# A macaron block with gated delta attention on 8 cores: the same operations, issued in another order

### What does this kernel compute?

```python
x = x + 0.5 * ffn(layernorm(x))        # f1: gated hidden layer 128->512, two GELU layers 512->512, back to 128
x = x + attn(layernorm(x))             # "n": gated delta rule, 8 heads of 128, then an MLP ("m") 128->512->128
x = x + 0.5 * ffn(layernorm(x))        # f2: the same weights as f1

def step(S, inp):                      # the recurrence inside attn, over the 512 tokens, for each head
    q_t, k_t, v_t, a_t, b_t = inp
    kS = jnp.einsum('bhk,bhkv->bhv', k_t, S)
    bk = (b_t[..., None] * k_t)[..., :, None]
    S = a_t[..., None, None] * (S - bk * kS[..., None, :]) + bk * v_t[..., None, :]
    o = jnp.einsum('bhk,bhkv->bhv', q_t, S)
    return (S, o)
# q, k = l2norm(silu(n @ Wq)), l2norm(silu(n @ Wk)); v = silu(n @ Wv); alpha, beta = sigmoid(n @ Wa), sigmoid(n @ Wb)
```

### Which lines change?

The call lists of GpSimd, VectorE (`dve`), ScalarE (`act`) and TensorE (`pe`) are reordered. No function, no wait, no tile and no shape changes. The core of the diff, for both inversions and joins:

```diff
@@ -399,11 +399,12 @@
-            inverse("f1", 0), inverse("f1", 1), inverse("n", 0), invert(0), scaled_k(0), scaled_v(0), scaled_k(1), scaled_v(1)
-            scaled_q(1), invert(1), scaled_k(2), split_low("w12", 0), split_low("w12", 1), residual(0), inverse("m", 0)
-            split_low("h1", 0), split_low("h1", 1), scaled_v(2), split_low("h1", 2), split_low("h1", 3), scaled_v(3), scaled_q(2)
-            scaled_q(3), split_low("h2", 0), split_low("h2", 1), split_low("h2", 2), split_low("h2", 3), inverse("f2", 0)
-            hidden_low(0, 0, 1, 2, 3), residual(1), inverse("m", 1), inverse("f2", 1), hidden_low(1, 0, 1, 2, 3)
+            inverse("f1", 0), inverse("f1", 1), inverse("n", 0), scaled_k(0), scaled_k(1), invert(0), scaled_v(0)
+            scaled_k(2), scaled_v(1), scaled_q(1), invert(1), scaled_v(2), scaled_q(2), split_low("w12", 0)
+            split_low("w12", 1), inverse("m", 0), split_low("h1", 0), scaled_v(3), split_low("h1", 1), scaled_q(3)
+            split_low("h1", 2), split_low("h1", 3), residual(0), split_low("h2", 0), inverse("f2", 0)
+            split_low("h2", 1), split_low("h2", 2), hidden_low(0, 0, 1, 2, 3), split_low("h2", 3), residual(1)
+            inverse("m", 1), inverse("f2", 1), hidden_low(1, 0, 1, 2, 3)
@@ -726,21 +727,23 @@
...
-            carry(0), decayed_k(0), decayed_k(1), sub_blocks(0), result("f1", 1), n_moments(1), inverse("n", 1), n_rows(1)
-            n0_rows(1), squares("Q", 0), squares("Q", 1), norms("Q", 0), inverted(0), squares("K", 2), squares("K", 3, 0)
-            gates_abs(1), unit_newton(0), unit_q(0), unit_q(1), gates_log(1), whole_block(0), squares("K", 3, 1), norms("K", 1)
-            joined(0, 0), decayed_q(0, 0), joined(0, 1), cumulated(1), joined(0, 2), carry(1), joined(0, 3), new_state(0)
-            decayed_k(2), decayed_k(3, 0), decayed_q(0, 1), decayed_q(1, 0), decayed_k(3, 1), rhs(1, 0), sub_blocks(1)
-            decayed_q(1, 1), squares("Q", 2), squares("Q", 3), rhs(1, 1), norms("Q", 1), unit_newton(1), attended(0), unit_q(2)
-            unit_q(3), new_state(1, 0), inverted(1), new_state(1, 1), attended(1), m_moments(0), decayed_q(2, 0), m_rows(0)
-            whole_block(1), decayed_q(2, 1), decayed_q(3, 0), joined(1, 0), decayed_q(3, 1), joined(1, 1), joined(1, 2)
-            joined(1, 3), m_result(0), f2_moments(0), rhs(2), f2_rows(0), new_state(2, 0), input_low(0), rhs(3, 0)
-            new_state(2, 1), gating("f2", 0, 0), attended(2), rhs(3, 1), gating("f2", 0, 1, 2, 3), attended(3), gelu_low(0, 0)
...
+            norms("K", 0), gates_log(0), cumulated(0), decayed_k(0), decayed_k(1), sub_blocks(0), result("f1", 1)
+            n_moments(1), inverse("n", 1), n_rows(1), squares("Q", 0), squares("Q", 1), inverted(0), norms("Q", 0)
+            gates_abs(1), unit_newton(0), whole_block(0), unit_q(0), gates_log(1), joined(0, 0), squares("K", 2)
+            squares("K", 3, 0), squares("K", 3, 1), joined(0, 1), norms("K", 1), decayed_q(0, 0), joined(0, 2)
+            unit_q(1), cumulated(1), joined(0, 3), new_state(0), n0_rows(1), decayed_k(2), decayed_k(3, 0)
+            decayed_q(0, 1), carry(0), decayed_q(1, 0), carry(1), decayed_k(3, 1), rhs(1, 0), decayed_q(1, 1)
+            sub_blocks(1), squares("Q", 2), squares("Q", 3), rhs(1, 1), norms("Q", 1), attended(0), unit_newton(1)
+            new_state(1, 0), unit_q(2), new_state(1, 1), inverted(1), attended(1), unit_q(3), decayed_q(2, 0)
+            whole_block(1), joined(1, 0), joined(1, 1), joined(1, 2), decayed_q(2, 1), decayed_q(3, 0), joined(1, 3)
+            m_moments(0), rhs(2), m_rows(0), decayed_q(3, 1), new_state(2, 0), rhs(3, 0), new_state(2, 1), m_result(0)
+            f2_moments(0), rhs(3, 1), f2_rows(0), attended(2), input_low(0), gating("f2", 0, 0)
...
@@ -918,22 +921,24 @@
...
-            proj_silu("V", 1), n_T(1), proj_silu("K", 2), proj_silu("K", 3, 0), negated(0), proj_silu("K", 3, 1), n_exps(1)
-            n_log(1), turned("TK", 2, 0), turned("TQ", 0, 0), turned("TK", 2, 1), placed(0, 0), joined(0, 0), placed(0, 1)
-            n_log_k(1), turned("TK", 3, 0), placed(0, 2, 3), joined(0, 1), grown(2), grown(3, 0), exps(1), joined(0, 2), decays(2)
-            joined(0, 3), decays(3, 0), grown(3, 1), turned("TK", 3, 1), decays(3, 1), turned("TQ", 0, 1), solved(0)
-            turned("TQ", 1), diagonals(2), diagonals(3), proj_silu("Q", 2), solved(1, 0), outputs(0, 0), proj_silu("Q", 3)
-            split_high("w12", 0), split_high("w12", 1), proj_silu("V", 2, 0), outputs(0, 1), solved(1, 1), outputs(1)
-            turned("TQ", 2), split_high("h1", 0), split_high("h1", 1), split_high("h1", 2), split_high("h1", 3)
-            split_high("h2", 0), split_high("h2", 1), split_high("h2", 2), split_high("h2", 3), negated(1), turned("TQ", 3)
-            proj_silu("V", 2, 1), proj_silu("V", 3), placed(1, 0, 1), joined(1, 0), placed(1, 2, 3), m_input(0), joined(1, 1)
-            m_gelus(0, 0, 1, 2), joined(1, 2), m_gelus(0, 3), joined(1, 3), solved(2), input_T("f2", 0), outputs(2, 0)
...
+            proj_silu("Q", 0), proj_silu("Q", 1), proj_silu("V", 0), n_T(1), proj_silu("V", 1), proj_silu("K", 2)
+            proj_silu("K", 3, 0), proj_silu("K", 3, 1), negated(0), n_exps(1), turned("TK", 2, 0), n_log(1)
+            joined(0, 0), turned("TK", 2, 1), placed(0, 0), placed(0, 1), turned("TK", 3, 0), joined(0, 1)
+            turned("TQ", 0, 0), placed(0, 2, 3), n_log_k(1), grown(2), joined(0, 2), grown(3, 0), decays(2)
+            joined(0, 3), grown(3, 1), decays(3, 0), solved(0), decays(3, 1), turned("TK", 3, 1), turned("TQ", 0, 1)
+            turned("TQ", 1), exps(1), diagonals(2), diagonals(3), proj_silu("Q", 2), proj_silu("Q", 3), outputs(0, 0)
+            outputs(0, 1), split_high("w12", 0), solved(1, 0), solved(1, 1), split_high("w12", 1), outputs(1)
+            turned("TQ", 2), proj_silu("V", 2, 0), negated(1), turned("TQ", 3), split_high("h1", 0)
+            split_high("h1", 1), proj_silu("V", 2, 1), joined(1, 0), placed(1, 0, 1), joined(1, 1), proj_silu("V", 3)
+            placed(1, 2, 3), joined(1, 2), split_high("h1", 2), joined(1, 3), solved(2), m_input(0)
+            split_high("h1", 3), outputs(2, 0), m_gelus(0, 0, 1, 2), m_gelus(0, 3), outputs(2, 1), split_high("h2", 0)
+            solved(3, 0), input_T("f2", 0), split_high("h2", 1), split_high("h2", 2), solved(3, 1), silu("f2", 0, 0)
...
@@ -1239,29 +1244,30 @@
...
-            step("V", 1), gates_T(1), gates_logits(1), step("K", 2), step("K", 3, 0), sub_join(0, 0), step("K", 3, 1)
-            sub_join(0, 1), step("TK", 2, 0), step("TQ", 0, 0), step("TK", 2, 1), step("TK", 3, 0), join(0, 0), step("KQ", 0, 0)
-            step("G", 2, 0), join(0, 1), step("G", 2, 1), gates_sums(1), step("G", 3, 0), join(0, 2), masked(2), masked(3, 0)
-            join(0, 3), step("G", 3, 1), step("TK", 3, 1), masked(3, 1), step("TQ", 0, 1), solve(0), output(0, 0), step("TQ", 1)
-            update(0), step("KK", 2), step("KK", 3, 0), step("KQ", 0, 1), step("KQ", 1, 0), step("KK", 3, 1), state_keys(1, 0)
-            step("Q", 2, 0), step("KQ", 1, 1), solve(1, 0), step("Q", 2, 1), step("Q", 3), update(1, 0), state_keys(1, 1)
-            step("V", 2, 0), output(0, 1), solve(1, 1), attend(0), update(1, 1), state_queries(1), output(1), step("TQ", 2)
-            attend(1), step("KQ", 2, 0), sub_join(1, 0), step("TQ", 3), step("V", 2, 1), step("V", 3, 0), sub_join(1, 1)
-            step("V", 3, 1), step("KQ", 2, 1), step("KQ", 3, 0), join(1, 0), step("KQ", 3, 1), join(1, 1), m_T(0)
-            m_way_up(0, 0, 1, 2), join(1, 2), m_way_up(0, 3), m_way_down(0, 0, 1, 2), join(1, 3), m_way_down(0, 3), state_keys(2)
-            state_queries(2, 0), solve(2), update(2, 0), input_T("f2", 0), output(2, 0), update(2, 1), state_keys(3, 0)
...
+            slots("f1", 1, 10, 20), step("Q", 0), step("Q", 1), step("V", 0), step("V", 1), gates_T(1)
+            gates_logits(1), step("K", 2), step("K", 3, 0), step("K", 3, 1), sub_join(0, 0), sub_join(0, 1)
+            step("TK", 2, 0), join(0, 0), step("TK", 2, 1), step("G", 2, 0), step("TK", 3, 0), join(0, 1)
+            step("TQ", 0, 0), step("G", 2, 1), gates_sums(1), step("KQ", 0, 0), join(0, 2), step("G", 3, 0), masked(2)
+            join(0, 3), masked(3, 0), step("G", 3, 1), step("TK", 3, 1), solve(0), masked(3, 1), step("TQ", 0, 1)
+            update(0), step("TQ", 1), step("KK", 2), step("KK", 3, 0), step("KQ", 0, 1), step("KQ", 1, 0)
+            step("KK", 3, 1), state_keys(1, 0), step("KQ", 1, 1), step("Q", 2, 0), state_keys(1, 1), step("Q", 2, 1)
+            step("Q", 3), output(0, 0), output(0, 1), attend(0), solve(1, 0), solve(1, 1), state_queries(1)
+            update(1, 0), update(1, 1), step("V", 2, 0), output(1), step("TQ", 2), attend(1), step("KQ", 2, 0)
+            sub_join(1, 0), step("TQ", 3), sub_join(1, 1), step("V", 2, 1), join(1, 0), step("KQ", 2, 1), join(1, 1)
```

(62 more changed lines are left out.)

### What does the profiler show before the change?

One profiled execution on the slowest core, in us unless ns is written; L12 is line 12 of the kernel. 1 busy time (PEld: TensorE's weight loads), 2 busy tenths in 40 slices (PEclk: granted clock), 3 DMA queues, 4 the chain that ended last, 5 costly groups with the idle time before them and its releaser, 6 DMA issues.

```text
span 238.3 us, 5214 instructions; the slowest of 8 cores (226.7 to 238.3 us)
## 1 busy us (share of the span) xinstructions
PE 206.4 (87%) x2106; PEld 179.2 (75%) x2106; DVE 116.2 (49%) x333; ACT 125.2 (53%) x249; POOL 67.9 (29%) x118
## 2 busy tenths in 40 slices
PE   4599999997998427997998897399899999998795
PEld 4488876896973124996995796368799999998795
DVE  3331036600559997651078998806354560524420
ACT  2043256988956304999628519147705244536641
POOL 4000020000067920000004788739940130310400
PEclk9999999999999955899999999769999999999999
DMA  6979200000000000000000000000000000000000
GB/s 130 291 185 314 76 0 1 0 4 0 0 0 0 1 3 3 3 4 3 0 3 0 0 1 0 3 6 3 3 0 1 3 0 3 0 3 22 0 3 22
DMA packets 3127, 6.51 MB, mean 27 GB/s; under 512 B 544, under 2 KB 1824, under 8 KB 2848
## 3 DMA queue, kind: packets, MB, share of 16 engines
q1 hardware_dynamic: 2256, 5.65, 8.1%
q10 hardware_dynamic: 848, 0.54, 0.9%
HBM read 5.92 MB, written 0.26 MB: 26 GB/s over the span
## 4 chain that ended last, share of the span: by engine, by line
PE 66%; ACT 11%; issue 8%; DVE 6%; POOL 5%; DMA 4%; ACTq 0%; DVEq 0%; POOLq 0%
PE bank L1002 12%; PE bank L1054 8%; PE bank L1080 5%; PE bank L977 4%; PE bank L958 4%; DMA cols<-in_cols 4%; PE bank L960 4%; PE bank L959 4%; PE bank L1011 2%; POOL T L376 2%; POOL P L373 2%; PE bank L1108 2%; PE bank L1197 2%; ACT MT L826 2%; PE bank L1078 2%
## 5 line engine op out<-in xcount | busy, mean ns | idle before, releaser
L1002 PE MATMUL bank<-V,h 128*128 128x256 f32 x128 | 29.0, 380 | 0.0
L1002 PEld LDWEIGHTS bank<-V,h 128*128 128x128 f32 x128 | 24.0, 190 | 4.2 <-DVE V L476 0.7
L1054 PE MATMUL bank<-wqkv,nT 128*128 128x512 f32 x48 | 25.4, 654 | 1.5 <-DVE MT L603 1.3
L958 PE MATMUL bank<-l_hi,h_hi 128*128 128x256 f32 x64 | 18.9, 295 | 1.2 <-POOL l_lo L388 1.2
L373 POOL TENSOR_TENSOR P<-A,T 128x15 f32<-128x15 f32 (+7 forms) x30 | 9.1, 303 | 34.0 <-DVE A L629 31.8
L960 PE MATMUL bank<-l_hi,h_lo 128*128 128x256 f32 x64 | 18.1, 283 | 0.0
L959 PE MATMUL bank<-l_lo,h_hi 128*128 128x256 f32 x64 | 18.1, 283 | 0.0
L1108 PE MATMUL bank<-Dm,LT 32*32 32x32 f32 x256 | 3.9, 222 | 14.6 <-issue 11.6
L1054 PEld LDWEIGHTS bank<-wqkv,nT 128*128 128x128 f32 x48 | 8.9, 207 | 9.7 <-issue 5.8
L1108 PEld LDWEIGHTS bank<-Dm,LT 32*32 32x32 f32 x256 | 3.5, 134 | 15.7 <-issue 15.7
L345 POOL TENSOR_TENSOR QT<-QT,oT 128x1024 f32<-128x1024 f32 x1 | 2.4, 2361 | 43.0 <-PE bank L1080 43.0
(11 more groups left out here) (207 smaller groups left out, 533.8 us busy)
## 6 DMA issues: line engine op xcount, KB each, us to landing
h<-in_h SPq DMA_DIRECT2D x2, 1024.0 KB, 11.7
wqkv<-in_wqkv SPq DMA_DIRECT2D x3, 512.0 KB, 19.7
w<-in_w SPq DMA_DIRECT2D x1, 512.0 KB, 5.9
wo<-in_wo SPq DMA_DIRECT2D x1, 512.0 KB, 20.3
wm<-in_wm SPq DMA_DIRECT2D x2, 256.0 KB, 19.2
w<-in_w ACTq DMA_DIRECT2D x1, 256.0 KB, 12.0
out_x<-xin SPq DMA_DIRECT2D x2, 128.0 KB, 1.8
xin<-in_x ACTq DMA_DIRECT2D x1, 128.0 KB, 3.2
```

The source lines that it names most:

```text
L958: pe.matmul(out, w_hi, x_hi, start=start, stop=False)
L1002: last = pe.matmul(out, w[:, k, col], hidden(n, a, layer - 1)[:, k, :], start=(k == 0), stop=(k == KB - 1))
L1054: pe.matmul(out[:, :], nT[:, C * c:C * c + C], wqkv[:, x, 512 * g:512 * g + 512], start=True, stop=True).then_inc(FULL[kind], 1)
```

### How long did it take before?

| what | value |
|---|---|
| time, median of 3 runs | 235.2 us (234.58 to 236.76) |
| profiled execution: span of the slowest core (core 4) | 238.3 us |
| profiled execution: spans of the other seven cores | 226.7 to 233.8 us |
| TensorE matmul busy | 206.4 us (87%) |
| ScalarE busy | 125.2 us (53%) |
| VectorE busy | 116.2 us (49%) |
| GpSimd busy | 67.9 us (29%) |

### Faster or slower?

New time over old: 0.947, so faster.

| | kernel before | kernel after |
|---|---|---|
| time, median | 234.89 us (4 runs) | 225.16 us (4 runs) |
| ratio after to before | | 0.947, 95% interval 0.938 to 0.956 |
| profiled execution: span of the slowest core | 238.3 us (core 4) | 230.9 us (core 1) |
| profiled execution: the other seven cores | 226.7 to 233.8 us | 215.0 to 225.1 us |

The kernel is faster by 5.3%; 224.2 us had been forecast. The profiled execution after was the longest of the four, 232.6 us, through its slowest core: its median core took 217.0 us, that of the other three 215.8 to 219.1 us.

What follows compares the result with a forecast made beforehand. TensorE was taken to bound the kernel, waiting behind the two 16x16 inversions. 8 us at the first and 2.5 plus 2.5 us at the second make 13, less about 2 leaves 11: 224.2 us, range 217.5 to 231.0.

Steps and rivals of the forecast that it cites:

- The first sub_join about 5 us earlier: First inversion's end: scalings moved and inverted(0) ahead of norms let the blocks start at about 77.5 us, sub_join about 5 us earlier.
- 3 us more from a better clock and a shorter chain in the first joins: First joins: chunk squares and Newton steps no longer all precede them, clock falls less; 3 us, most of 0.34 x 10.99 us.
- 2.5 us from the pair of operations: Second inversion: GpSimd waits for V rather than scaling, so the pair of 3.26 us falls well under 1 us; 2.5 us.
- 2.5 us from less idle time and a better clock: Second inversion: less TensorE idle and a better clock give about 2.5 us; 0.17 x 14.45 us bounds the clock's part.
- 2 us lost because the MLP no longer fills the second joins: Second joins: MLP and part of the projections no longer fill the gaps; a loss of about 2 us.
- The feared delay of the second inversion by `scaled_v(1)`: Slower case: late scaled_v(1) delays rhs(1, 0) and second inversion about 12 us against 8 gained; 239 us, slower 0.05.

### Why was the prediction right, and where its terms missed?

**The main cause, shown.** At both inversions the way from the end of GpSimd's 16x16 inversion to TensorE's first small product (the sub_join, which joins the inverted blocks) was held up by VectorE operations that stood still beside GpSimd's long operations. With only VectorE's and GpSimd's order changed there, and TensorE's and ScalarE's lists as before, the kernel took 226.2 us against 235.9 us (ratio 0.973), and the sum of its stages fell by 8.8 us, 5.5 of them before the first sub_join and 3.0 before the second. With the same places put back in the changed kernel the sum rose by 8.7 us and the time went back to 233.1 us (ratio 0.993). The whole change takes 11.9 us from that sum, so about three quarters are the work of these two engines, and about 3.1 us that of the rest of the change: TensorE's and ScalarE's new lists and the calls of VectorE and GpSimd that were moved elsewhere. The spans of the single cores, over all executions, agree: the median core took 230.0 us before, 221.2 with the two engines' part alone, 217.6 after the whole change and 227.5 with that part put back. The time itself, which is that of the slowest core, splits less sharply: 2.7% of the 5.3%.

**The first sub_join about 5 us earlier: right.** The forecast was that three operations of norms, 1.7 to 1.8 us each beside a scaling and about 0.2 us without, would leave the path. The stretch fell from 18.2 to 11.9 us, 6.3 us. With the four scalings and the old place of norms put back in the changed kernel it was 17.4 us, with the scalings alone 13.5, with norms alone 12.5. The Trainium skill ("SBUF — State Buffer", section "SBUF: two separate sides") says that VectorE and GpSimd share a pair of SBUF ports as an exclusive lock: of a GpSimd instruction and a VectorE one in a 2-port mode, or one with two SBUF inputs where the GpSimd instruction reads SBUF, the one that starts first has the pair for the whole instruction and the other is blocked. The traces agree: an operation on 32 columns with two SBUF inputs ended 0.05 us after the 1.90 us scaling it stood beside.

**3 us more from a better clock and a shorter chain in the first joins: wrong.** This is the term that failed. The first joins took 21.0 to 23.6 us before (median 22.2) and 19.7 to 27.7 us after (median 23.7). The granted clock over them, 0.79 to 0.92 before, was 1.00 on core 0 after, and 0.69 to 0.78 on the other seven. The windows of core 0 and then of core 1 of the kernel after, in the 8 us ahead of the first sub_join and over the joins (span, then busy us of TensorE, its weight loads, VectorE, ScalarE, GpSimd, granted clock):

```profile
68.40:76.40 8.00, 7.35 (x21) 3.13 (x21) 7.91 (x24) 4.72 (x9) 4.68 (x12) 1.00 0.01 2
76.40:96.10 19.70, 16.25 (x504) 14.65 (x503) 14.82 (x50) 16.84 (x32) 0.00 (x0) 1.00 0.01 4
```

```profile
71.90:79.90 8.00, 7.35 (x22) 3.17 (x21) 7.92 (x24) 4.74 (x9) 4.65 (x12) 1.00 0.01 2
79.90:104.70 24.80, 21.84 (x504) 19.81 (x503) 14.80 (x50) 16.82 (x32) 0.00 (x0) 0.72 0.01 3
```

The same work, 7.35 us busy of 8 at full clock ahead of it, and 5.1 us between them behind it. Before the change part of the low clock fell into the wait ahead of the sub_join, where TensorE had little to do (0.71 to 0.89 in those 8 us, about 1.1 us busy) and it cost little. The forecast multiplied busy time by the missing clock and took the dip to go with the wait. What the wait alone does shows in the version with only VectorE's and GpSimd's part, in which it is gone too; these are its core 0 and its core 1 over the first joins:

```profile
76.30:97.40 21.10, 17.60 (x506) 15.22 (x507) 14.75 (x51) 17.49 (x37) 2.77 (x2) 1.00 0.01 3
```

```profile
78.40:101.70 23.30, 18.95 (x506) 15.95 (x506) 14.90 (x51) 17.37 (x36) 2.73 (x2) 0.93 0.02 4
```

There the clock did get better, 1.00 on three cores and 0.93 on five, though the joins did not get shorter (21.1 us on the three, 23.1 to 23.6 on the five). So the clock of 0.69 to 0.78 came with the rest of the change, the new lists of TensorE and ScalarE and the other moved calls of VectorE, not with the end of the wait alone. With all of it and the clock at 1.00, on core 0, the first joins take 19.7 us, 1.4 us less than without the rest at 1.00 (one projection fewer lies in this stretch); at the median the low clock takes 4.0 us. Which of the moved calls lowers it was not tried.

**At the second inversion 2.5 us from the pair of operations: right; 2.5 us from less idle time and a better clock: right in sum.** The pair that writes the diagonal blocks fell from 3.26 to 0.61 us, and the stretch to the second sub_join from 39.4 to 34.1 us, 5.3 us. Part of it is that the state's update no longer stands between `inverted` and the value that the sub_join waits for; before, TensorE sat 2.96 us behind that value. With the two engines' order alone the stretch was 36.4 us. The remaining 2.3 us came only with the rest of the change; on one core of the version without them TensorE had 1.98 us of waits in this stretch, and in the changed kernel 0.2 us.

**2 us lost because the MLP no longer fills the second joins: about 1.6 us were lost, and a better clock gave them back.** The second joins fell from 21.6 to 16.3 us and the tail rose by the same 5.3 us, from 60.3 to 65.6. But before, only two of the eight cores had a clock of 1.00 in the second joins, and these took 20.0 us; the others, at 0.86 to 0.93, took 21.1 to 25.1 us. After, seven cores had 1.00 there and took 16.0 to 16.7 us. At equal clock, then, 3.7 us left the joins and 5.3 us came to the tail.

**Not foreseen: 1.7 us in the second half of the first feed-forward.** Before, TensorE waited twice there for the decay exponents, here on core 7:

```profile
54.90 0.66 PE L1078 MATMUL bank<-ident,KR 128*128 128x128 f32 x4 [1.06 <-ACT MT L826]
55.93 0.66 PE L1078 MATMUL bank<-ident,KR 128*128 128x128 f32 x4 [0.38 <-ACT MT L826]
```

After, with `decays(0)` ahead of `grown(1, 0)` on ScalarE and the G steps moved on TensorE, neither wait is in that core's trace. Which of the moves removed them was not tried.

So the total, 11 us forecast and 9.7 to 12.5 us measured, is right because errors nearly cancel. That it came so near is luck in part. In terms of the stages: 11, less the 3 us that the first joins were to lose and the 1.5 us by which they grew, plus 1.3 us more at the first sub_join and 0.3 at the second, plus the 2 us of filling that, net of the clock, were not lost, plus the 1.7 us that were not foreseen, is 11.8 us, beside the 11.9 us of the stages. The feared delay of the second inversion by `scaled_v(1)`, now behind `scaled_k(2)` and so behind `exps(1)`, did not occur: the stretch that holds it became shorter.

### What carries over to other kernels?

When two engines of this kind, VectorE and GpSimd, run side by side, look at the short operations beside the long ones: a 0.2 us operation that takes the rest of a 1.9 us neighbour is the sign. Where such operations stand in a chain that another engine waits for, move the long ones to a time when their engine waits anyway, or put the chain's operations ahead of the others; here the first alone gave 4.9 and the second alone 3.9 of 5.5 us. And don't count a dip of the granted clock as part of the wait in which it shows: compare the cores and the versions stage by stage. Here the wait was gone in two versions; the first joins ran at 0.93 to 1.00 with only VectorE's and GpSimd's part, and at 0.69 to 0.78 on seven of eight cores with the whole change.

### What did the runs show of the hardware?

The holding goes by the form of the operation, not by its size. Beside a scaling of 1.90 us, operations with two SBUF inputs on 16 or 32 columns took 1.67 to 1.82 us, and the tensor_scalar on SBUF took 2.1 us and more for a pair of 0.61; VectorE's two transposes of 128x512 were not held: 1.11 and 1.01 us beside scalings and 1.14 and 1.04 us without. It goes the other way too: before the change two of the inversion's steps, about 0.3 us each, took 1.22 and 1.12 us while VectorE multiplied Q by its norms (2.44 us for two).

```profile
139.61 1.22 POOL L376 TENSOR_TENSOR T<-T,P 128x48 f32<-128x48 f32 x1
140.91 1.12 POOL L373 TENSOR_TENSOR P<-A,T 128x39 f32<-128x39 f32 x1
```

The second surprise is how much cores of one execution differ: 215.0 us for core 0 after, whose mean granted clock was 1.000, and 230.9 us for core 1 at 0.926, on the same instructions. On core 1 the clock fell to its lower level (1.2 GHz, 0.50 of full speed) a few microseconds after the 32x32 products began, with TensorE busy 1.31, 1.04 and 1.38 us in windows of 2 us (span, busy us, granted clock):

```profile
80.00:82.00 2.00, 1.31 (x140) 1.00 0.00 0
82.00:84.00 2.00, 1.04 (x113) 1.00 0.03 8
84.00:86.00 2.00, 1.38 (x35) 0.79 0.00 0
86.00:88.00 2.00, 2.00 (x60) 0.50 0.03 8
```

Core 0 went through the same products with 1.69, 1.15 and 1.17 us busy and kept 1.00. What decides between them was not tried.

One thing that differs between the cores does show. TensorE can stand still inside a run of 128 short products, for which the profile names no other engine. In the version with VectorE's and GpSimd's part alone it did so on core 1, between the 115th and the 116th product of the first sub_join:

```profile
78.43 1.16 PE L1108 MATMUL bank<-Dm,LT 32*32 32x32 f32 x115 [1.37 <-issue]
82.30 0.32 PE L1108 MATMUL bank<-Dm,LT 32*32 32x32 f32 x13 [2.71 <-issue]
```

Five of its cores have this gap, of 2.2 to 2.7 us, and they are the five whose clock fell in the first joins and which took 23.1 to 23.6 us there; the three without it kept 1.00 and took 21.1 us. In the changed kernel only core 5 has it, and six other cores fell all the same, so it is not the only reason. What causes the gap is open. The metric is the slowest of eight cores, so such a stretch is paid for as soon as one core falls.
